# The last attention group: another order of weight split, exponent, key spread and probability spread

### What does this kernel compute?

```python
q = (h @ Wq.T), k = (h @ Wk.T), v = (h @ Wv.T)      # [32 sequences, 32 steps, 32 heads, 64]
q, k = q * cos + rotate_half(q) * sin, k * cos + rotate_half(k) * sin
s = where(q_pos >= k_pos, q @ k.T / 8, -inf)
out = softmax(s) @ v                                 # per head
x = x + out @ Wo.T + bo
...
x = x + moe(conv(x))
```

### What was edited?

On GpSimd, the split of the last group's value weights moves from behind the last three sums of rotated q and k to behind the first of them; the split of the output weights stays behind the last sum, but moves ahead of one wait. On ScalarE, the head of the value weights moves ahead of two copies of the previous group's output, the exponent of the first half moves ahead of the key spread of the second half, the first half's probabilities are spread three blocks, then one, where they were one, one, two, and the second half's last two blocks are no longer spread there. VectorE spreads these two blocks, and TensorE waits for both engines.

```diff
@@ -337,6 +337,7 @@
         prob_ready = sem("prob_ready")
         prob_turned = sem("prob_turned")
         prob_spread = sem("prob_spread")
+        last_spread = sem("last_spread")
         attended = sem("attended")
         o_headed = sem("o_headed")
         o_split = sem("o_split")
@@ -615,6 +616,8 @@
                     pe.wait_ge(v_ready, g * 4 + 4)
                 elif attended_in(g, half) is ps_o:
                     pe.wait_ge(o_split, g * 4 + 2)
+                else:
+                    pe.wait_ge(last_spread, 1)
 
                 pe.matmul(attended_in(g, half)[0:HEAD_DIM, 0, 0:STEPS], warm[:, 0:HEAD_DIM], warm[:, 0:STEPS], start=True, stop=True,
                           skip_group_check=True)
@@ -921,7 +924,7 @@
                 for b in blocks:
                     part = slice(STEPS * b, STEPS * (b + 1))
                     last = nc.scalar.copy(p_bd[part, half, :, STEPS * (b % 2):STEPS * (b % 2 + 1)], turned[part, half, :, :])
-                if b == TILE_B - 1:
+                if b == TILE_B - 1 or len(blocks) == 2 and (g, half) == (GROUPS - 1, 1):
                     last.then_inc(prob_spread, 1)
 
             def group(g):
@@ -945,20 +948,20 @@
                 head_o(g, 0)
                 head_o(g, 1)
                 spread_k(g + 1, 0)
+                head_v(g)
                 head_o(g, 2)
                 head_o(g, 3)
-                spread_k(g + 1, 1)
-                head_v(g)
                 head_w_o(g, WO_LAST_AT)
                 exponent(g + 1, 0)
-                spread_p(g + 1, 0, range(1))
+                spread_k(g + 1, 1)
                 take_v(g + 1, range(1))
-                spread_p(g + 1, 0, range(1, 2))
+                spread_p(g + 1, 0, range(3))
                 take_v(g + 1, range(1, 2))
                 exponent(g + 1, 1)
-                spread_p(g + 1, 0, range(2, TILE_B))
+                spread_p(g + 1, 0, range(3, TILE_B))
                 take_v(g + 1, range(2, 4))
-                spread_p(g + 1, 1)
+
+                spread_p(g + 1, 1, range(2))
                 for n in range(4):
                     head_o(g + 1, n)
 
@@ -1177,6 +1180,11 @@
                 softmax_back(g + 1, 0)
                 softmax_front(g + 1, 1)
                 softmax_back(g + 1, 1)
+                dve.wait_ge(prob_turned, (g + 1) * 2 + 2)
+                for b in range(2, TILE_B):
+                    part = slice(STEPS * b, STEPS * (b + 1))
+                    last = nc.vector.tensor_copy(p_bd[part, 1, :, STEPS * (b % 2):STEPS * (b % 2 + 1)], turned[part, 1, :, :])
+                last.then_inc(last_spread, 1)
                 for n in range(4):
                     tail_o(g + 1, n)
 
@@ -1464,12 +1472,13 @@
                 group(g, g * 4 + SPLITS)
             group(GROUPS - 3, 4 * (GROUPS - 3) + SPLITS, last=True)
             add_products(GROUPS - 1, 0, 1)
+
+            split_all(raw_v, V_AT, 4 * (GROUPS - 2) + SPLITS + 1, v_w_ready)
             add_products(GROUPS - 1, 1, 0)
             add_products(GROUPS - 1, 1, 1)
+            split_all(raw_o, WO_LAST_AT, 4 * (GROUPS - 2) + SPLITS + 2, o_w_ready)
 
             pool.wait_ge(qk_rotated, 4 * GROUPS)
-            split_all(raw_v, V_AT, 4 * (GROUPS - 2) + SPLITS + 1, v_w_ready)
-            split_all(raw_o, WO_LAST_AT, 4 * (GROUPS - 2) + SPLITS + 2, o_w_ready)
             zero_conv(1)
             split_conv(1)
```

### Where does the old version spend its time?

How to read it: one execution, slowest core, us unless ns; L and a number is a source line. 1 busy time by engine, 2 the same in 40 slices (tenths; PEclk the granted TensorE clock), 3 DMA queues, 4 the chain that set the end, 5 groups by cost and what they waited for, 6 DMA issues and landing times.

```text
span 382.2 us, 19021 instructions
## 1 busy us (share of the span) xinstructions
PE 357.4 (94%) x8005; PEld 256.2 (67%) x8005; DVE 306.6 (80%) x716; ACT 228.8 (60%) x507; POOL 199.0 (52%) x171
## 2 busy tenths in 40 slices
PE   7899999899987999999999999999967999999995
PEld 3788888864645565764665656656546698888884
DVE  2677777779978979979799799798835887988886
ACT  4468888864568477585665774856657354444342
POOL 9345777754726757588479476788686000000000
PEclk9999999999998999999999999999988899999998
DMA  7491000017714344553642544525461200000000
GB/s 278 178 394 67 0 0 0 0 55 158 169 29 92 124 112 96 160 119 72 197 110 82 145 103 146 130 55 157 100 130 27 32 3 3 2 27 28 0 27 27
DMA packets 20742, 34.72 MB, mean 91 GB/s; under 512 B 11376, under 2 KB 12912, under 8 KB 20464
## 3 DMA queue, kind: packets, MB, share of 16 engines
q1 hardware_dynamic: 20304, 34.26, 32.5%
q10 hardware_dynamic: 416, 0.16, 0.2%
HBM read 15.54 MB, written 1.05 MB: 43 GB/s over the span
## 4 chain that ended last, share of the span: by engine, by line
PE 75%; DVE 9%; ACT 4%; issue 3%; DMA 3%; POOL 2%; SPq 2%; DVEq 0%; ACTq 0%; POOLq 0%
PE ps_qk L469 11%; PE ps_qk L470 10%; PE ps_qk L471 10%; PE ps_s L487 5%; PE ps_s L604 5%; PE ps_o L469 4%; PE ps_o L470 4%; PE ps_o L471 4%; PE ps_o L487 4%; PE ps_o L628 3%; PE ps_s L469 3%; PE ps_s L471 3%; PE ps_s L470 3%; PE ps_s L480 2%; SPq L410 2%
## 5 line engine op out<-in xcount | busy, mean ns | idle before, releaser
L1417 POOL TENSOR_TENSOR arena<-arena,w_gru 128x1024 f32<-128x1024 f32 x16 | 37.4, 2355 | 37.4 <-DMA w_gru<-arena 37.3
L923 ACT COPY p_bd<-turned 32x512 f32<-32x512 f32 x64 | 39.4, 615 | 18.9 <-DVE turned L1133 18.3
L469 PE MATMUL ps_qk<-hs_hi,w_lo 128*128 128x512 f16 (+2 forms) x132 | 49.0, 374 | 0.4 <-DVE hs_lo L1185 0.3
L471 PE MATMUL ps_qk<-hs_hi,w_hi 128*128 128x512 f16 (+2 forms) x132 | 48.9, 373 | 0.0
L470 PE MATMUL ps_qk<-hs_lo,w_hi 128*128 128x512 f16 (+2 forms) x132 | 48.9, 373 | 0.0
L1417 POOL TENSOR_TENSOR arena<-conv_bd,xT 128x1024 f32<-128x1024 f32 x16 | 37.8, 2362 | 17.6 <-DMA xT<-conv_bd 17.6
L883 ACT COPY k_bd<-arena 64x1024 f32<-64x1024 f32 x32 | 33.3, 1042 | 21.8 <-POOL arena L1417 21.6
L469 PE MATMUL ps_o<-w_hi,hs_lo 128*128 128x256 f16 x128 | 35.2, 275 | 3.5 <-POOL w_lo L1424 3.5
L469 PE MATMUL ps_s<-o_hi,w_lo 128*128 (+1 forms) x128 | 34.9, 273 | 0.5 <-DVE arena L1305 0.5
L470 PE MATMUL ps_o<-w_lo,hs_hi 128*128 128x256 f16 x128 | 35.2, 275 | 0.0
L471 PE MATMUL ps_o<-w_hi,hs_hi 128*128 128x256 f16 x128 | 35.2, 275 | 0.0
(11 more groups left out here) (180 smaller groups left out, 1050.4 us busy)
## 6 DMA issues: line engine op xcount, KB each, us to landing
w_gru<-arena SPq DMA_DIRECT2D x64, 128.0 KB, 2.5
xT<-conv_bd SPq DMA_DIRECT2D x64, 128.0 KB, 2.3
raw_qk<-w_qk_dram SPq DMA_DIRECT2D x6, 512.0 KB, 3.3
arena<-w_first_dram SPq DMA_DIRECT2D x1, 2520.0 KB, 10.3
arena<-w_first_dram SPq DMA_DIRECT2D x1, 2100.0 KB, 15.1
raw_v<-w_v_dram SPq DMA_DIRECT2D x7, 256.0 KB, 2.6
raw_o<-w_o_dram SPq DMA_DIRECT2D x7, 256.0 KB, 2.8
w_gru<-w_conv_dram SPq DMA_DIRECT2D x2, 512.0 KB, 3.3
```

The source lines that it names most:

```text
L469: pe.matmul(ps, a_lo, b_hi, start=first, stop=False)
L471: return pe.matmul(ps, a_hi, b_hi, start=False, stop=last)
L923: last = nc.scalar.copy(p_bd[part, half, :, STEPS * (b % 2):STEPS * (b % 2 + 1)], turned[part, half, :, :])
L1417: nc.gpsimd.tensor_tensor(into, cosines, sines, ALU.add).then_inc(qk_rotated, 1)
```

### How fast was the old version?

| what | value |
|---|---|
| time, median of 3 runs | 384.75 us (383.89 to 386.73) |
| profiled execution: its own time, its span | 384.09 us, 382.2 us |
| TensorE busy | 357.4 us, 94% of the span |
| VectorE busy | 306.6 us, 80% |
| ScalarE busy | 228.8 us, 60% |
| GpSimd busy | 199.0 us, 52% |
| granted TensorE clock, mean | 0.984 of full speed |

### Did it help?

The kernel now needs 1.0% less time.

The changed kernel takes 381.53 us (median, 380.65 to 382.41) beside 385.34 us (383.89 to 387.22) for the kernel before, each the median of six runs. The ratio is 0.990 with a 95% interval of 0.9871 to 0.993: a real gain of about 1%, 3.8 us, where 378.1 us had been forecast with a range of 376.4 to 380.2. The forecast missed by 3.4 us.

The account below looks back on a forecast made before the run. Between 270 and 300 us the kernel was taken as bound by a chain of waits across engines, not throughput. Terms 3.49 + 0.84 + 1.25 = 5.6 us, plus about 1 us estimated, gave 378.1 us, range 376.4 to 380.2.

Parts of the forecast that it names:

- the value weights: GpSimd's split of the values' weights, placed ahead of two last rotated sums, fills idle time; TensorE's 3.49 us wait goes.
- the clock of the scores: The second half's 64 score products, behind TensorE's 3.49 us stand, fall from 1.94 to 1.10 us: another 0.84 us.
- the last spread: Four copies of the last probabilities, 2.50 us on ScalarE; two on idle VectorE save 1.25 us if no slower than 0.62.
- the clock of the output projection: About 1 us more, an estimate, for other products at the low clock behind the same waits; some short waits stay.
- The rival in the prediction: VectorE's copies run several times longer than ScalarE's, clock stays low to output projection: about 385.5 us; within 1% had 0.07.

### Why was the prediction wrong?

The main cause: the two copies that the change gave to VectorE were each held until a GpSimd instruction beside them ended. They took 3.07 us together instead of the 0.85 us that they take when GpSimd is quiet, and what TensorE then waited cost it its clock as well. With GpSimd's split of the convolution's weights put off until the copies were done, and nothing else altered, the kernel took 378.54 us instead of 381.53 (6.4 us under the kernel before of its session, where the change as built gained 3.8). That this is only 0.4 us from the forecast is in part luck: about 1 us of the forecast was an estimate.

**Right: the value weights.** The prediction said that the split of the values' weights would fit into GpSimd's waits for its DMA, and that TensorE's wait of 3.49 us would go. It went: the value projection follows the output projection of the group before without a gap. **Right: the clock of the scores.** The second half's 64 score products were to fall from 1.94 us to 1.10, and did. (The prediction took the 1.10 us for the group before; it is that of the same group's first half.)

**Wrong: the last spread.** The prediction gave half of the last probability spread's 2.50 us, four copies on ScalarE, to VectorE and booked 1.25 us for it, "if a VectorE copy is no slower than ScalarE's 0.62". That condition was the step that failed: the two copies took 0.59 and 2.48 us. The prediction called VectorE idle and took that to mean free; it did not look at what GpSimd does at that moment. GpSimd's timeline before, the last instruction of the split of the convolution's weights:

```profile
290.43 2.35 POOL L1442 TENSOR_TENSOR arena<-w_gru,arena 128x1024 f16<-128x1024 f32 x1
```

In the old order it ended at 292.78 us and the spread began at 292.66, so the two hardly met; the new order brings the softmax 5.0 us forward and GpSimd's last work only 2.4, both measured from the start of the last group's first scores, so now they meet in full. With ScalarE spreading all four blocks in the new order the kernel took 381.78 us, so the half on VectorE, as built, was worth 0.25 us by the medians, which is within the noise. With VectorE's half alone in the old order, where GpSimd had just ended, both copies were done in 0.85 us and the kernel took 382.92 us, 2.0 us under the 384.95 of before.

That it is the copy which is held, and not all of VectorE's work, is shown by another form. With two transposes straight into place, beside the same GpSimd instructions, VectorE took 0.71 us for each and was not held; the kernel took 378.70 us. The Trainium skill, SBUF — State Buffer, section "Who interferes with whom", states that GpSimd and VectorE share one pair of ports, that a VectorE copy can take both of its ports where a form with one input outside that mode does not, and that whoever comes first keeps the pair for the whole instruction. The traces agree: both held copies ended 0.28 to 0.29 us behind the end of a GpSimd instruction, and the transposes did not wait. That ports are what the copy waited for is the section's account; the runs show the hold and what it costs, not the ports.

**Wrong: the clock of the output projection.** About 1 us was to come back because fewer products would run at the low clock. Some did: the second half's attention took 1.16 us where it had taken 1.99. But the held copies left TensorE idle for 2.52 us ahead of it, and then the granted clock fell to 0.50 and eight products of the output projection ran 0.43 us apart instead of 0.22. With GpSimd put off TensorE kept the full clock there. With ScalarE spreading all four blocks TensorE waited 1.84 and 0.73 us and seven products ran up to 0.43 us apart as well: what the clock gives back hung on the same spread being short. TensorE's timeline, the second half's attention before, then the start of the residual's transposing (`turn_residual`) after and with GpSimd put off:

```profile
295.21 0.23 PE L619 MATMUL ps_s<-warm 128*64 128x32 f16 x1 [1.29 <-ACT p_bd L923]
295.38 1.99 PE L628 MATMUL ps_s<-p_bd,v_s 64*64 64x64 f32 x64
```

```profile
300.96 1.05 PE L703 MATMUL ps_s<-tab,x 128*128 128x128 f32 x8
```

```profile
296.35 1.05 PE L703 MATMUL ps_s<-tab,x 128*128 128x128 f32 x8
```

Up to that, measured from those first scores, the changed kernel needed 25.46 us and the one with GpSimd put off 22.62. Of these 2.84 us, 1.21 were there when the output projection began, and the rest, 1.63, was its lower clock.

**The rival in the prediction** named this outcome in part: copies several times longer than ScalarE's and a clock that stays low, with 385.5 us as its price. Its mechanism came, with one copy four times as long as ScalarE's, but on top of the gain of the order, and it was priced as if it would eat all of that: 4.0 us above what was measured. The prediction gave 0.07 to any time within 1% of before; the measured gain of 1.0% lies at the edge of that.

**Open.** The trace of the kernel with GpSimd put off gives back 1.3 us between the start of the residual's transposing and the end (79.85 us instead of 78.54). Of this, 0.9 us lies behind VectorE's last instruction, in the last stores of the output (issues of the output's stores after, then with GpSimd put off; the last figure is the median us from issue to landing):

```profile
out_dram<-arena SPq DMA_DIRECT2D x2, 128.0 KB, 1.8
```

```profile
out_dram<-arena SPq DMA_DIRECT2D x2, 128.0 KB, 2.6
```

The traces of the five other kernels measured here show 1.8. Why these stores took longer in that one execution is open, and so are the 0.4 us in between. From the last group's first scores to VectorE's last instruction the change gained 4.63 us and putting GpSimd off another 2.47, where the timed medians show 3.8 and 3.0. One trace of each kernel can't settle differences of that size, since the start of those scores alone wanders by 2.2 us between the traces; what makes it wander lies before 130 us and was not looked for.

### What carries over to other kernels?

Before work is moved to an idle VectorE, read what GpSimd does in the same microseconds: a copy of float32 within SBUF can be held for a whole GpSimd instruction, and the trace shows it as a long copy, not as a wait. Where both must run, put GpSimd's non-urgent work behind the copy, or use a form that is not held, here a transpose that also saves the copy. A reorder that brings one engine's work forward by more than another's makes overlaps that the old trace does not show. And a wait of TensorE that a change was to shorten can cost twice, as time and as clock: here 1.21 us until the output projection began and 1.63 us in its products.

### What did the runs show of the hardware that was not expected?

- A held copy is counted as busy: the same copy of 32x512 float32 on VectorE showed 0.59, 2.48 and, beside a quiet GpSimd, 0.42 us. In the profile of the changed kernel VectorE looks busier (309.7 us against 306.6), of which 2.2 us (3.07 - 0.85) is waiting.
- Unhindered, that copy takes 0.42 us on VectorE, a third less than the 0.62 on ScalarE and less than a transpose of the same shape (0.71). The Trainium skill, VectorE: DVE Perf Modes, section "Mode 2×_2P — use both read ports for one tensor", tells that a float32 copy within SBUF can use both ports to move two elements at a time; the traces agree in that the copy is the fastest of the three.
- Where the low clock fell differed with the waits. Before, waits of 1.14 and 1.29 us stood ahead of the last group's two attentions, and the second one (1.99 us instead of 1.16) and the first products behind it ran at the low clock. With the change one wait of 2.52 us stood ahead of the second attention, which still ran in 1.16 us, and the eight products behind it were slow. With GpSimd put off, waits of 0.60 us ahead of that attention and 0.73 us behind it left the granted clock at 1.00.
